# Graph attention kernel: query product turned, key-weight split on GpSimd, first batch's side work reordered

## The edit

The query term comes out of TensorE with features on the partitions at once, so the row copy and its transposes go; three ones products stand between its four parts, and the warm-up has 24 of them instead of 22. `kvnz` holds the nonzero test of the key rows, taken once instead of four times. The identity is loaded with the late constants. The low halves of the key weights (`wkl`) are made by GpSimd ahead of its `x_low`, and ScalarE makes all four high halves first. For batch 0, the zeroing of `va` goes to GpSimd, the row sums of batch 2 ahead of the first shift, the label mask of batch 1 between the first two shifts, and ScalarE's last labels and edge terms of batch 1 ahead of the first exponential.

```diff
...
 
         block = ctx.enter_context(nc.Block())
         SMALL = 3
-        LATE = 5
-        WARM = 22
+        LATE = 6
+        WARM = 24
 
         XP = 2
         U0 = HG
...
             sp.dma_start(w2T, a["w2T"]).then_inc(s_w2, 16)
             sp.dma_start(qT[:], a["qT"]).then_inc(s_q_in, 16)
             sp.dma_start(kvx[:], a["kvx"]).then_inc(s_kvx, 16)
-            sp.dma_start(ident[:], a["ident"]).then_inc(s_id, 16)
             for dst, src in ((bself, "bself"), (bkc, "bkc"), (bo, "bo")):
                 sp.dma_start(dst[:], a[src]).then_inc(s_small, 16)
             sp.dma_start(wkT[:], a["wkT"]).then_inc(s_wk, 16)
...
             sp.dma_start(xn0, a["xn"][0]).then_inc(s_xn0, 16)
             sp.dma_start(wq[:], a["wq"]).then_inc(s_wq, 16)
             sp.dma_start(bsrow[:], a["bself_row"].to_broadcast([P, F])).then_inc(s_late, 16)
-            for dst, src in ((bqc, "bqc"), (bqd, "heads"), (wb, "wb"), (pmask, "pmask")):
+            for dst, src in ((bqc, "bqc"), (bqd, "heads"), (wb, "wb"), (pmask, "pmask"), (ident, "ident")):
                 sp.dma_start(dst[:], a[src]).then_inc(s_late, 16)
             load_mask(0)
             load_rows(1, 0)
...
                     ones_product()
 
             def query():
-
                 pe.wait_ge(s_q_in, 16)
                 pe.wait_ge(s_w2, 16)
-                for c in range(FC):
-                    mm = nc.tensor.matmul(gen[0:B, 0, :], qT[:, c, :], w2T[:, c, :], start=(c == 0), stop=(c == FC - 1))
+                for f in range(FC):
+                    for c in range(FC):
+                        mm = nc.tensor.matmul(gen[:, 0, f * B:(f + 1) * B], w2T[:, c, f * P:(f + 1) * P], qT[:, c, :],
+                                              start=(c == 0), stop=(c == FC - 1))
+                    if f < FC - 1:
+                        ones_product()
                 mm.then_inc(s_q, 1)
-
-            def query_columns():
-                pe.wait_ge(s_id, 16)
-                pe.wait_ge(s_qrow, 1)
-                for f in range(FC):
-                    mm = nc.tensor.transpose(gen[:, 0, f * B:(f + 1) * B], qrow[:, f * P:(f + 1) * P], ident[0:B, 0:B])
-                mm.then_inc(s_qt, 1)
 
             def key_self_feat():
                 pe.wait_ge(s_onesr, 1)
...
                     nc.tensor.matmul(gen[:, 1, 0:KV], ones_r[:], kvh[:, c, :], start=(c == 0), stop=False)
                     mm = nc.tensor.matmul(gen[:, 1, 0:KV], ones_r[:], kvl[:, c, :], start=False, stop=(c == FC - 1))
                 mm.then_inc(s_kvs, 1)
-                query_columns()
                 for f in range(FC):
                     cols = slice(f * P, (f + 1) * P)
                     for c in range(FC):
...
             act.wait_ge(s_kvx, 16)
             for c in range(FC):
                 nc.scalar.activation(kvh[:, c], kvx[:, c], ACT.Copy).then_inc(s_kvh, 1)
-            act.wait_ge(s_q, 1)
-            nc.scalar.activation(qrow[:], gen[0:B, 0, :], ACT.Copy).then_inc(s_qrow, 1)
             act.wait_ge(s_small, 16 * SMALL)
             act.wait_ge(s_wk, 16)
             def wk_high(c):
...
                 nc.scalar.activation(sfkvh[:, c, :], sfkv[:, c].rearrange("p b m -> p (b m)"), ACT.Identity,
                                      bias=bself[:, c:c + 1]).then_inc(s_sfkh, 1)
 
-            wk_high(0)
-            wk_high(1)
-            key_feat_high(0)
-            wk_high(2)
-            key_feat_high(1)
-            wk_high(3)
-            key_feat_high(2)
-            key_feat_high(3)
+            for c in range(FC):
+                wk_high(c)
+            for c in range(FC):
+                key_feat_high(c)
             act.wait_ge(s_wo, 16)
             act.wait_ge(s_sfkl, FC)
             for c in range(2):
...
             act.wait_ge(s_sf, FC)
             x_high(1)
             labels(1, range(1, L, LG))
+            labels(1, range(2, L, LG))
+            edge_terms(1)
 
             def batch(b, slot, i, ahead):
                 n, other = b + 1, 1 - slot
...
                     else:
                         act.wait_ge(s_sub, b * T + (t + 1))
                     nc.scalar.activation(z[slot][:, t, :], z[slot][:, t, :], ACT.Exp).then_inc(s_exp, 1)
-                    if b == 0 and t == 0:
-                        labels(1, range(2, L, LG))
-                    if b == 0 and t == 1:
-                        edge_terms(1)
                     if ahead == 2 and b > 0 and t + 1 < LG:
                         labels(b + 2, range(t + 1, L, LG))
                     if ahead == 2 and b > 0 and t + 1 == LG:
...
                 dve.wait_ge(s_kvh, c + 1)
                 nc.vector.tensor_tensor(kvl[:, c], kvx[:, c], kvh[:, c].bitcast(F32), ALU.subtract).then_inc(s_kvl, 1)
 
-            dve.wait_ge(s_qt, 1)
+            dve.wait_ge(s_q, 1)
+            dve.wait_ge(s_kvs, 1)
             nc.vector.tensor_copy(qb[:].rearrange("p c b -> p (c b)"), gen[:, 0, 0:FC * B]).then_inc(s_qb, 1)
-            dve.wait_ge(s_kvs, 1)
+            nc.vector.tensor_scalar(kvnz[:].rearrange("p b m -> p (b m)"), gen[:, 1, 0:KV], 0.0, None, ALU.not_equal).then_inc(s_kvnz, 1)
             dve.wait_ge(s_qb, 1)
+            dve.wait_ge(s_kvnz, 1)
             for f in range(FC):
-                nc.vector.scalar_tensor_tensor(sfkv[:, f], gen[:, 1, 0:KV].rearrange("p (b m) -> p b m", m=M), 0.0,
-                                               qb[:, f, :].unsqueeze(2).to_broadcast([P, B, M]), ALU.not_equal, ALU.mult).then_inc(s_kvq, 1)
+                nc.vector.tensor_tensor(sfkv[:, f], kvnz[:], qb[:, f, :].unsqueeze(2).to_broadcast([P, B, M]), ALU.mult).then_inc(s_kvq, 1)
             dve.wait_ge(s_small, 16 * SMALL)
             nc.vector.tensor_tensor(bosum[:], bo[:, 0], bo[:, 1], ALU.add).then_inc(s_bo, 1)
 
...
                 dve.wait_ge(s_sfk, f + 1)
                 nc.vector.tensor_tensor(whole, whole, aff[:, f // 2, f % 2, 0:KV], ALU.add).then_inc(s_sfkf, 1)
 
-            def wk_low(c):
-                dve.wait_ge(s_wkh, c + 1)
-                nc.vector.tensor_tensor(wkl[:, c], wkT[:, c], wkh[:, c].bitcast(F32), ALU.subtract).then_inc(s_wkl, 1)
-
             def key_feat_low(f):
                 dve.wait_ge(s_sfkh, f + 1)
                 nc.vector.scalar_tensor_tensor(sfkvl[:, f, :], sfkv[:, f].rearrange("p b m -> p (b m)"), bself[:, f:f + 1], sfkvh[:, f, :].bitcast(F32),
...
                 nc.vector.tensor_tensor(wol[:, c], woT[:, c], woh[:, c].bitcast(F32), ALU.subtract).then_inc(s_wol, 1)
 
             key_feat(0)
-            wk_low(0)
             key_feat(1)
             key_feat_low(0)
-            wk_low(1)
             key_feat(2)
             key_feat_low(1)
             key_feat(3)
             key_feat_low(2)
             key_feat_low(3)
-            wk_low(2)
-            wk_low(3)
 
             dve.wait_ge(s_bo, 1)
             nc.vector.tensor_tensor(bosum[:], bosum[:], bself[:], ALU.add).then_inc(s_bo, 1)
...
             dve.wait_ge(s_cst, 16)
             g_low(0, 6)
             g_low(0, 7)
-            label_mask(1)
             add_query(0, 0, 3)
             sf_low(0, 0)
             value_low(2, 1)
...
                     dve.wait_ge(s_bx, b * T + T)
                     label_sum(n, 0)
                     label_sum(n, 1)
-                if ahead == 2 and b > 0:
+                if ahead == 2:
                     row_sums(b + 2, 0, xn[:], s_xnin, b * 32 + 48)
                 shift(b, slot, 0)
-                if ahead == 2 and b > 0:
+                if b == 0:
+                    label_mask(1)
+                elif ahead == 2:
                     label_mask(b + 2)
                 shift(b, slot, 1)
-                if b == 0:
-                    dve.wait_ge(s_vp, D * len(v_chunks))
-                    nc.vector.memset(va[:].bitcast(F32), 0.0).then_inc(s_vz, 1)
-                    row_sums(2, 0, xn[:], s_xnin, 48)
                 total(b, slot, 0)
                 shift(b, slot, 2)
                 total(b, slot, 1)
...
                                     accum_op=ALU.add).then_inc(s_ya, 16)
 
             for c in range(FC):
+                pool.wait_ge(s_wkh, c + 1)
+                nc.gpsimd.tensor_tensor(wkl[:, c], wkT[:, c], wkh[:, c].bitcast(F32), ALU.subtract).then_inc(s_wkl, 1)
+            for c in range(FC):
                 x_low(0, c)
             sf_low(0, 0, 0)
             sf_low(0, 0, 1)
...
             pool.wait_ge(s_vp, D * len(v_chunks))
             bias(0, 0, 0)
             bias(0, 0, 1)
+            nc.gpsimd.memset(va[:].bitcast(F32), 0.0).then_inc(s_vz, 1)
             bias(0, 0, 2)
 
             def batch(b, slot, i, ahead):
```

More of the change, by code:

```diff
@@ L109, in build @@
             [("c4", [D * QG, B, M], F32)],
+            [("kvnz", [P, B, M], F32)],
             [("ones_r", [P, P], F32R)],
             [("bsrow", [P, F], F32)],
-            [("qrow", [B, F], F32)],
             [("sfkvh", feats, F32R)],
@@ L119, in build @@
```

(9 more changed lines are left out.)

## What the kernel has to compute

```python
row_zero = v.sum(-1) == 0
q_exp = jnp.where(row_zero[..., None], 0.0, q[:, None, :])
self_feat = jnp.concatenate([v, q_exp], -1) @ W_self.T + b_self
output = self_feat
for d in range(2):
    A = adj_f if d == 0 else jnp.swapaxes(adj_f, 1, 2)
    A = A[:, :, :20, :]
    cond, vb = A.sum(-1), A @ w_bias + b_bias
    # _gat_attention
    kv = self_feat[:, :20]
    qh = (self_feat @ Wq[d].T + bq[d]).reshape(B, N, H, dh)
    kh = (kv @ Wk[d].T + bk[d]).reshape(B, 20, H, dh)
    aff = jnp.einsum('bnhd,bmhd->bnhm', qh, kh) / np.sqrt(dh)
    aff = jnp.where(cond[:, :, None, :] > 0, aff, NEG) + vb[:, :, None, :]
    w = jax.nn.softmax(aff, axis=-1)
    out_t = jnp.einsum('bnhm,bmf->bnhf', w, kv)
    output = output + jnp.einsum('bnhf,hgf->bnhg', out_t, Wout[d]) + bout[d]
return v + relu(output)
```

## Baseline

| quantity | value |
|---|---|
| median of 3 runs | 663.14 us (662.91 to 663.55) |
| profiled execution, time | 662.91 us |
| profiled execution, span | 661.1 us |
| mean granted TensorE clock | 0.991 |
| busy: TensorE, VectorE, GpSimd, ScalarE | 97%, 78%, 66%, 59% |
| TensorE busy, 100 to 110 us | 2.75 of 10 us, clock 0.66 |
| TensorE busy, 110 to 120 us | 8.65 of 10 us, clock 0.83 |
| TensorE waiting for GpSimd's normalised weights, up to 125 us | 5.8 us in 3 waits |

### Profiler output for the unedited kernel

How to read it: one execution, slowest core, us unless ns; L and a number is a source line. 1 busy time by engine, 2 the same in 40 slices (tenths; PEclk the granted TensorE clock), 3 DMA queues, 4 the chain that set the end, 5 groups by cost and what they waited for, 6 DMA issues and landing times.

```text
span 661.1 us, 10066 instructions
## 1 busy us (share of the span) xinstructions
PE 640.3 (97%) x3802; PEld 559.0 (85%) x3802; DVE 518.0 (78%) x727; ACT 386.9 (59%) x705; POOL 434.8 (66%) x401
## 2 busy tenths in 40 slices
PE   9999995999999999999999999999999999999995
PEld 6877893898989897988889897998889898989793
DVE  4886775877888697978887797969797788867665
ACT  4635635856657474856576474857485665744433
POOL 0401366774979659775979478874977587966953
PEclk9999996999999999999999999999999999999999
DMA  9964423761849357553848275744857194835151
GB/s 363 390 240 125 141 84 126 174 238 53 218 150 237 101 115 261 130 186 72 278 103 263 49 178 188 176 164 90 275 92 234 55 236 133 236 107 113 49 138 64
DMA packets 53888, 109.51 MB, mean 166 GB/s; under 512 B 27791, under 2 KB 37775, under 8 KB 46863
## 3 DMA queue, kind: packets, MB, share of 16 engines
q1 hardware_dynamic: 51678, 93.13, 43.2%
q0 software_dynamic: 2160, 15.73, 13.2%
HBM read 88.05 MB, written 20.78 MB: 165 GB/s over the span
## 4 chain that ended last, share of the span: by engine, by line
PE 57%; DVE 21%; POOL 9%; ACT 8%; issue 3%; DMA 1%; SPq 1%; POOLq 0%; ACTq 0%
PE aff L497 19%; PE aff L477 11%; PE gen L444 5%; PE gen L446 5%; PE gen L445 5%; POOL z L1126 4%; DVE wtl L845 3%; DVE sff L831 3%; PE tp L507 3%; ACT wth L654 2%; ACT sfh L639 2%; POOL z L1138 2%; DVE bx L872 2%; DVE rsum L819 2%; DVE cond L876 2%
## 5 line engine op out<-in xcount | busy, mean ns | idle before, releaser
L497 PE MATMUL aff<-gh,sfl 128*128 128x320 f32 x512 | 116.7, 309 | 0.0
L497 PE MATMUL aff<-gl,sfh 128*128 128x320 f32 x512 | 116.6, 309 | 0.0
L497 PE MATMUL aff<-gh,sfh 128*128 128x320 f32 x512 | 116.6, 309 | 0.0
L444 PE MATMUL gen<-xh,w1h 128*128 128x512 f32 x256 | 105.8, 413 | 1.6 <-DVE sff L831 1.6
L1107 POOL TENSOR_TENSOR xl<-x,xh 128x512 fp32r<-128x512 f32 x62 | 84.2, 1403 | 34.3 <-ACT xh L621 34.3
L1114 POOL TENSOR_TENSOR z<-cb,bx 128x640 f32<-128x640 f32 x64 | 98.5, 1572 | 9.2 <-PE tp L446 9.2
L1111 POOL TENSOR_TENSOR sfl<-sff,sfh 128x512 fp32r<-128x512 f32 x48 | 61.3, 1288 | 64.7 <-ACT sfh L639 64.7
L445 PE MATMUL gen<-xl,w1h 128*128 128x512 f32 x256 | 101.7, 397 | 0.0
L446 PE MATMUL gen<-xh,w1l 128*128 128x512 f32 x256 | 101.6, 397 | 0.0
L771 ACT ACTIVATE z<-z 128x640 f32<-128x640 f32 x64 | 47.2, 738 | 89.3 <-POOL z L1126 89.3
L634 ACT ACTIVATE prod<-msk,wb 128x160 f32<-128x160 int32 x176 | 90.2, 587 | 5.3 <-DVE bx L872 3.4
(11 more groups left out here) (128 smaller groups left out, 1194.8 us busy)
## 6 DMA issues: line engine op xcount, KB each, us to landing
x<-in_x SPq DMA_DIRECT2D x16, 1024.0 KB, 8.5
xn<-in_xn SPq DMA_DIRECT2D x31, 512.0 KB, 5.4
sff<-in_x POOLq DMA_DIRECT2D x15, 1024.0 KB, 8.7
out_y<-sff SPq DMA_DIRECT2D x15, 1024.0 KB, 4.9
msk<-in_mask SPq DMA_DIRECT2D x17, 880.0 KB, 7.7
cb<-c_scratch SPq DMA_DIRECT2D x16, 320.0 KB, 6.9
nz<-nz_scratch SPq DMA_DIRECT2D x16, 256.0 KB, 3.4
wkT<-in_wkT SPq DMA_DIRECT2D x1, 2048.0 KB, 10.4
```

Source lines behind the costliest of these rows:

```text
L444: nc.tensor.matmul(acc, lh, rh, start=first, stop=False)
L497: mm = nc.tensor.matmul(aff[:, t % 2, half, 0:SH], s, g[:, f, slot, half * SH:(half + 1) * SH], start=(f == 0 and i == 0), stop=(f == FC - ...
```

## Forecast, written ahead of the run

TensorE was taken as busy for 97% of the span, so only its waits could be saved. Sum: 663.1 + 0.2 (query) + 1.7 (GpSimd move) - 3.1 (batch 0) = 661.9 us, range 659.0 to 665.2.

## Measured

The edit cost 0.65% of the run time.

The changed kernel takes 667.41 us (667.32 to 667.74) against 663.07 us (662.91 to 663.55): the ratio is 1.0065, with a 95% interval from 1.0048 to 1.0083, so it is 4.3 us slower. Times are medians of several executions; windows, rows and chains come from one profiled execution each. The profiled execution took 667.49 us with a span of 665.7 us, 4.6 us more than before.

A forecast was written before the change was run, and what follows sets the result against it.

The forecast's parts named there:

- The move to GpSimd costs 1.7 us, because TensorE waits for its chunks: Prologue: low key-weight halves on GpSimd end between 26.5 and 30 us, so TensorE waits about 1.7 us more.
- The strongest way to the other side: Prologue: GpSimd needs 3.4 us a chunk, the wait becomes 5 us and lowers TensorE's clock; 665.5 us; no own chance given.
- The query part costs 0.2 us: Prologue: 32 full-weight passes, at most 4.3 us, plus three ones products replace product and transposes; net +0.2 us.
- Batch 0 gives back 3.1 us: Batch 0: edge terms end near 90 us, so everything behind the value loads comes about 3.1 us earlier.
- What the later wait absorbs: Batch 0: row sums and mask hold shifts back by one to two us, absorbed by TensorE's later wait.

## Looking back

### Why the prediction missed

Forecast was 661.9 us, range 659.0 to 665.2; measured 667.41. The direction was wrong.

**The main cause.** Making the low halves of the key weights on GpSimd held up VectorE. While GpSimd subtracted from SBUF, the VectorE operations with two SBUF operands took up to about as long as a whole GpSimd chunk each: the four `sfkv` products, which put the query term into the features of the key rows and whose new form reads both operands from SBUF, took 9.88 us instead of 1.68, TensorE waited 5.2 us for what follows from them, and ran at a clock of 0.67 and 0.65 from 25 to 35 us. With these halves alone put back on VectorE (and ScalarE's order there with them) the kernel took 661.96 us instead of 667.41, and its first score came 5.6 us earlier. The Trainium skill, "SBUF — State Buffer", section "Who interferes with whom", states the rule: "A DVE instruction with two SBUF inputs contends with a GpSimd instruction that reads SBUF". This case agrees: the products took 2.15 to 2.68 us beside chunks of 2.41 to 2.66 us, and 0.48 us when, with GpSimd still running beside them, one operand was in PSUM. Two smaller parts make up the rest of the outcome: a longer query part (+3.4 us), mostly by a lower TensorE clock, and a shorter batch 0 (-4.4 us).

The account, from the cuts at the first score of batches 0 and 1 in each kernel's profiled execution; the time is the median of all (the fourth row's profiled execution took 664.93 us):

| kernel | first score at, us | batch 0, us | time, us |
|---|---|---|---|
| before | 77.88 | 43.49 | 663.07 |
| after | 86.84 | 39.06 | 667.41 |
| after, key-weight halves on VectorE | 81.20 | 39.13 | 661.96 |
| after, products with a PSUM operand | 84.13 | 39.25 | 663.97 |
| after, query product of before | 84.00 | 39.99 | 665.30 |
| before, batch 0 reordered | 77.80 | 39.62 | 659.05 |

**Step by step.**

- *The move to GpSimd costs 1.7 us, because TensorE waits for its chunks.* This is the step that failed, and it turned the direction. The chunks were sized well (2.54 us each, done at 26.29 us, within "between 26.5 and 30 us" but for 0.2), but TensorE never waited for them. The cost came from what GpSimd did to VectorE, and was 86.84 - 81.20 = 5.64 us, the first score with the halves on GpSimd and with them back on VectorE. I had looked only at who waits for the moved work, not at who runs beside it. The strongest way to the other side that I named, 5 us of wait with a low clock, had about the right size by luck, for a reason that did not occur: chunks of 3.4 us. Its 665.5 us also lay above the 665.2 us at which my range ended.
- *The query part costs 0.2 us.* Mis-sized: 3.4 us, by the first score at 81.20 us in the changed kernel with the halves back on VectorE and at 77.80 in the kernel before with batch 0 reordered (the two differ in the query product and in the form of the `sfkv` products). At full clock 0.2 us was right: eight passes took 0.80 us, under the bound of 0.136 each, and passes and ones products together 4.19 us against 3.96 us before. The term that the sum lacked is the lower clock. With the halves on VectorE it was 0.61 and 0.71 of full speed from 10 to 20 us, and about 3.2 us of the 3.4 are products at twice their full-clock price. This is read from the chain of waits, and no run isolates it.
- *Batch 0 gives back 3.1 us.* The mechanism was right: edge terms, then value loads, then GpSimd's wait, which fell from 5.50 to 1.32 us. The size was 4.4 us, and 3.9 us when the reordering was made alone. The extra lies, by the rows, again with the two engines; no run isolates it. VectorE's second `xl` operation (the low half of batch 1's rows), a piece of the chain before the first shift, took 2.06 us beside GpSimd's third bias addition before. After, it started while GpSimd was zeroing `va`, which reads nothing, and took 0.68 us; with the reordering alone it took 0.68 us too. By source line, before and then after (ns, shortest/median/longest):

```profile
L1022 DVE TENSOR_TENSOR xl<-x,xh x2: 1454/1759/2064, 80.4 to 81.8; 128x512 fp32r<-128x512 f32 x2
```

```profile
L999 DVE TENSOR_TENSOR xl<-x,xh x2: 680/1064/1448, 89.4 to 90.8; 128x512 fp32r<-128x512 f32 x2
```

  The same section of the Trainium skill says that such an operation contends with a GpSimd instruction that reads SBUF, not with one that only writes it. By that rule the zeroing lets `xl` pass, and the trace agrees: `xl` started at 90.77 us, within the zeroing from 90.24 to 91.20, and took 0.68 us.
- *What the later wait absorbs.* The delay came for one shift only. Counted from the first score, the first shift came no later (5.66 us, 5.92 before), since the shorter `xl` paid for the row sums; the second came 1.6 us later (9.13, 7.51 before), and the third stood where it had been (12.37, 12.35 before).

The measured terms add up to the difference of the two spans: 3.4 + 5.6 - 4.4 = 4.6 us. They do so by construction, being steps from one kernel to the next (query part first, then GpSimd); taken away first, the query part was worth only 2.1 us (667.41 to 665.30).

### What to carry to other kernels

Before moving an element-wise operation to GpSimd, list the VectorE operations that will run beside it and where their operands lie: here those with two SBUF operands took up to 2.8 us each, beside GpSimd chunks of 2.4 to 2.7 us, instead of about 0.5 us. The same goes for a change of form that takes an operand out of PSUM: beside GpSimd's subtractions that alone was worth about 3.4 us (667.41 to 663.97), and with GpSimd idle the four products took 1.70 us in the new form and 1.68 in the old. A bundle of changes should be priced stretch by stretch; this one holds a gain of 3.9 us (659.05 us with batch 0 reordered alone) that its prologue hid.

### What the runs showed of the hardware

- The collision was lopsided. VectorE's product went from 0.48 to about 2.6 us. GpSimd's four chunks took 10.15 us with the products beside them, and 9.68 and 9.88 us in the two runs in which fewer such operations met them (two or three `sfkvl`, the low halves of the key features, which take 0.55 us by themselves and took 1.86 to 2.77 us there); no run has the chunks alone.
- TensorE's granted clock fell to 0.50, its 1.2 GHz level, while the profile showed it busy without a gap. What it had done before was query passes that stream 16 columns each, with a ones product between groups of eight. In all three runs with the turned query the clock was below full speed between 10 and 20 us; in the three kernels with the query of before it was 1.00 there. How long it stayed low differed: until about 16.4 us in the changed kernel, 17.9 us with the halves back on VectorE.
- The two costs of the prologue did not add when taken away one at a time. Putting the query product of before back into the changed kernel gave 2.1 us (667.41 to 665.30) and not 3.4: TensorE, ready earlier, waited 4.6 us for the held `sfkvl` operations and ran at a clock of 0.50 from 25 to 30 us.
